# Expert outputs scattered to token rows instead of gathered by the tokens, in a four-layer transformer kernel

## What was changed

Behind the token scatters of a layer, GpSimd scatters 32 columns of 128 numbers (the pair's number, token + 2048 x choice) into a DRAM table of 40 x 128 numbers, `slot_rows`, which was filled with numbers of spare rows from 4096 on. SyncE loads the table as 40 x 128, TensorE transposes it, and VectorE casts it to integers in `row_i`. Each finished block is then scattered by GpSimd from SBUF to `tokens_y`, one row per pair; slots without a pair go to the spare rows. `cmb` loads a batch's 2 x 512 rows with two plain loads on SyncE. MERGE is replaced by another order with the new steps (`xi`, `it`) in the stream of the experts; `xi` stands behind `xt`, `it` at the fourth block. The string is left out here.

```diff
@@ -219,8 +219,9 @@
         slot_i = [sb(f"slot_i{i}", [P, 2, 16], I32) for i in range(2)]
         block_i = [sb(f"block_i{i}", [P, 40], I32) for i in range(2)]
         wblk = {0: Ring([wA[:, 512 * i:512 * i + 512] for i in range(6)] + [res[:, T * i:T * i + T] for i in range(4)]), 1: Ring([wA[:, 1152 * i:1152 * i + 1152] for i in range(3)])}
-        Xs, Ys = ([nc.dram_tensor(f"{n}{i}", (k * P, P), F32, kind="Internal").ap() for i in range(2)]
-                  for n, k in (("slots_x", 40), ("slots_y", NBLK)))
+        Xs, Yt, It = ([nc.dram_tensor(f"{n}{i}", (k * P, c), F32, kind="Internal").ap() for i in range(2)]
+                      for n, k, c in (("slots_x", 40, P), ("tokens_y", 72, P), ("slot_rows", 40, 1)))
+        row_i = [sb(f"row_i{i}", [P, 40], I32) for i in range(2)]
         small = Ring([sb(f"sm{i}", [P, 64])[:, :] for i in range(6)])
         smq = Ring([sb(f"sq{i}", [P, 64])[:, :] for i in range(3)])
         route = sb("route", [P, 3, 16, 8])
@@ -237,7 +238,7 @@
         c3s = [sb(f"c3{b}", [P, 6, 16]) for b in range(NB)]
 
         for n in ("ident", "ones", "blk8", "vecs", "hsel", "ssel", "ohalf", "tril8", "order8", "rt0",
-                  "iota40", "wqk1", "cos1", "sin1", "selq1", "selk1", "wvg1", "wo1", "lp1", "rt1", "la2", "rt2", "rb2"):
+                  "iota40", "rows", "wqk1", "cos1", "sin1", "selq1", "selk1", "wvg1", "wo1", "lp1", "rt1", "la2", "rt2", "rb2"):
             W[n] = sb("w_" + n, list(d[n].shape))
         for n in ("identb", "mdiagT", "selR", "lower", "onesb"):
             W[n] = sb("w_" + n, list(d[n].shape), BF16)
@@ -356,6 +357,10 @@
         idx_done, ids_done, xf_v, bh_v, cb_v = signals("experts_vector", 5)
         xt_sb, xf_a, bh_a, yb_a = signals("experts_scalar", 4)
         xs_zero = signals("slots_zeroed", 1, 16)
+        it_spare = signals("rows_preset", 1, 16)
+        it_put = [signals(f"rows_scattered{b}", 1, 16) for b in range(NB)]
+        it_in = signals("rows_loaded", 1, 16)
+        it_tr, it_done = signals("rows_turned", 1), signals("rows_ready", 1)
         xs_in = [signals(f"slots_filled{b}", 1, 16) for b in range(NB)]
         wb_in = [signals(f"block_weights{i}", 1, 16) for i in range(10)]
         xg_in = [signals(f"block_tokens{i}", 1, 16) for i in range(2)]
@@ -760,6 +765,14 @@
                 m.then_inc(*bd_mm.up(1, k))
                 wblk[1].give((k,), bd_mm.now())
                 tH.give(("h1", k), bd_mm.now())
+
+            def it(lay):
+                u = "it", lay
+                for w in misc.free(*u):
+                    pe.wait_ge(*w)
+                pe.wait_ge(*it_in.at(lay))
+                tr(misc(*u)[:, 0:40], tF(*u)[0:40, 0:P]).then_inc(*it_tr.up(lay))
+                tF.give(u, it_tr.now())
 
             def cmb(lay, b):
                 u = "cmb", lay, b
@@ -1007,7 +1020,7 @@
                 mm(accY(*u), wd3[:, s * P:(s + 1) * P], tH("h3", b, s), s == 0, s == 2).then_inc(*fd3_mm.up(b, s))
                 tH.give(("h3", b, s), fd3_mm.now())
 
-            return dict(ln1=ln1, ln2=ln2, ln3=ln3, qkv0=qkv0, bs=bs, bx=bx, q0=q0, k0=k0, ks0=ks0, rq0=rq0, v0=v0, kn0=kn0, sc=sc, tp=tp, yv=yv,
+            return dict(it=it, ln1=ln1, ln2=ln2, ln3=ln3, qkv0=qkv0, bs=bs, bx=bx, q0=q0, k0=k0, ks0=ks0, rq0=rq0, v0=v0, kn0=kn0, sc=sc, tp=tp, yv=yv,
                         wo0=wo0, rt=rt, rtT=rtT, dsp=dsp, xt=xt, xl=xl, up0=up0, dn0=dn0, gt1=gt1, up1=up1, dn1=dn1, cmb=cmb, rot=rot, ss1=ss1, vg1=vg1,
                         nrm1=nrm1, qk2=qk2, v2=v2, mx=mx, mxT=mxT, ex=ex, pv=pv, tail=tail, pj1=pj1, pj2=pj2,
                         ff2=ff2, fl=fl, fg3=fg3, fu3=fu3, fd3=fd3)
@@ -1348,6 +1361,11 @@
                 dv.wait_ge(*bu_mm.at("u", k))
                 dv.scalar_tensor_tensor(h, h, 0.5, misc("up1", k)[:, 0:384], ALU.mult, ALU.mult).then_inc(*bh_v.up("u", k))
                 misc.give(("up1", k), bh_v.now())
+
+            def it(lay):
+                dv.wait_ge(*it_tr.at(lay))
+                dv.tensor_copy(row_i[lay][:, :], misc("it", lay)[:, 0:40]).then_inc(*it_done.up(lay))
+                misc.give(("it", lay), it_done.now())
 
             def cmb(lay, b):
                 y = [tH("yg", lay, b, k) for k in range(2)]
@@ -1651,7 +1669,7 @@
                     add_x(3, b, accY("y3", b))
                     accY.give(("y3", b), xadd.now())
 
-            return dict(init=init, ln1=ln1, ln2=ln2, ln3=ln3, bm=bm, be=be, bd=bd, bv=bv, bo=bo, bx=bx, q0=q0, k0=k0, ks0=ks0, rq0=rq0,
+            return dict(it=it, init=init, ln1=ln1, ln2=ln2, ln3=ln3, bm=bm, be=be, bd=bd, bv=bv, bo=bo, bx=bx, q0=q0, k0=k0, ks0=ks0, rq0=rq0,
                         kn0=kn0, sc=sc, tp=tp, nz=nz, wo0=wo0, rt=rt, rts=rts, rtT=rtT, dsp=dsp, xl=xl, gt1=gt1, up1=up1, cmb=cmb, clr=clr, rot=rot, ss1=ss1, vg1=vg1,
                         nrm1=nrm1, qk2=qk2, v2=v2, mx=mx, mxT=mxT, tail=tail, cmb1=cmb1, pj2=pj2,
                         ff2=ff2, mk3=mk3, fl=fl, fg3=fg3, fu3=fu3, fd3=fd3)
@@ -1943,19 +1961,26 @@
                             .then_inc(*xs_in[b].up(lay))
                 tH.give(("tok", lay, b), xs_in[b].now())
 
-            def cmb(lay, b):
+            def xi(lay, b):
+                po.wait_ge(*idx_done.at(lay))
+                po.wait_ge(*it_spare.at())
+                po.wait_ge(*l1_in.at())
                 for k in range(2):
-                    u = "yg", lay, b, k
-                    for w in tH.free(*u):
-                        po.wait_ge(*w)
-                    for q in range(10):
-                        po.wait_ge(*ys_out[q].at(lay))
-                    for t in range(4):
-                        i = slot_i[lay][:, k, 4 * b + t:4 * b + t + 1].bitcast(U32)
-                        po.indirect_dma_start(tH(*u)[:, t * P:(t + 1) * P], None, Ys[lay], IndirectOffsetOnAxis(i, 0)) \
-                            .then_inc(*yg_in[b].up(lay))
-
-            return dict(nrm1=nrm1, qk2=qk2, mxT=mxT, xt=xt, cmb=cmb, ln2=ln2, bp=bp, bv=bv, ks0=ks0, clr=clr, rot=rot)
+                    for c in range(4 * b, 4 * b + 4):
+                        i = slot_i[lay][:, k, c:c + 1].bitcast(U32)
+                        po.indirect_dma_start(It[lay], IndirectOffsetOnAxis(i, 0), W["rows"][:, 16 * k + c:16 * k + c + 1], None) \
+                            .then_inc(*it_put[b].up(lay))
+
+            def stored(lay, q):
+                po.wait_ge(*it_done.at(lay))
+                po.wait_ge(*yb_a.at(lay, q))
+                for k in range(4 * q, min(4 * q + 4, NBLK)):
+                    i = row_i[lay][:, k:k + 1].bitcast(U32)
+                    po.indirect_dma_start(Yt[lay], IndirectOffsetOnAxis(i, 0), tH("y", lay, q)[:, k % 4 * P:k % 4 * P + P], None) \
+                        .then_inc(*ys_out[q].up(lay))
+                tH.give(("y", lay, q), ys_out[q].now())
+
+            return dict(nrm1=nrm1, qk2=qk2, mxT=mxT, xt=xt, ln2=ln2, bp=bp, bv=bv, ks0=ks0, clr=clr, rot=rot, xi=xi, st=stored)
 
         def sync(sy):
             def load(names, sig, view=None):
@@ -1976,7 +2001,9 @@
                 load(("blk8", "hsel", "identb", "mdiagT", "selR", "lower", "onesb", "ssel", "tril8", "order8", "rt0"), tabs_in)
                 load(("mwin", "selq0"), tabs_in, True)
                 load(("wo0", "outp0"), wo_in, True)
-                load(("iota40", "wqk1", "cos1", "sin1", "selq1", "selk1", "wvg1", "wo1", "lp1", "rt1", "la2", "rt2", "rb2"), l1_in)
+                load(("iota40", "rows", "wqk1", "cos1", "sin1", "selq1", "selk1", "wvg1", "wo1", "lp1", "rt1", "la2", "rt2", "rb2"), l1_in)
+                for x in It:
+                    sy.dma_start(x.rearrange("(q p) o -> q (p o)", p=P), d["spare"]).then_inc(*it_spare.up())
                 sy.wait_ge(*zeroed.at())
                 for x in Xs:
                     for q in range(10):
@@ -2006,12 +2033,22 @@
                 e = sy.value_load(block_i[lay][0:1, k:k + 1], min_val=0, max_val=7)
                 sy.dma_start(wblk[lay](k), d[f"moe{lay}"][e]).then_inc(*wb_in[k % len(wblk[lay].aps)].up(lay, k))
 
-            def stored(lay, q):
-                n = min(4, NBLK - 4 * q)
-                sy.wait_ge(*yb_a.at(lay, q))
-                sy.dma_start(Ys[lay][T * q:T * q + n * P].rearrange("(g p) c -> p g c", p=P),
-                             tH("y", lay, q)[:, 0:n * P].rearrange("p (g c) -> p g c", g=n)).then_inc(*ys_out[q].up(lay))
-                tH.give(("y", lay, q), ys_out[q].now())
+            def it(lay):
+                for b in range(NB):
+                    sy.wait_ge(*it_put[b].at(lay))
+                for w in tF.free("it", lay):
+                    sy.wait_ge(*w)
+                sy.dma_start(tF("it", lay)[0:40, 0:P], It[lay].rearrange("(q p) o -> q (p o)", p=P)).then_inc(*it_in.up(lay))
+
+            def cmb(lay, b):
+                for q in range(10):
+                    sy.wait_ge(*ys_out[q].at(lay))
+                for k in range(2):
+                    u = "yg", lay, b, k
+                    for w in tH.free(*u):
```

(38 more changed lines are left out.)

## The program it belongs to

```python
logits = x @ router_w.T                       # 2048 tokens x 8 experts
probs = softmax(logits); top_w, top_idx = top_k(probs, 2)
w_te = einsum('tk,tke->te', top_w, one_hot(top_idx, 8))
g = einsum('th,eih->tei', x, gate_w); u = einsum('th,eih->tei', x, up_w)
y = einsum('tei,ehi,te->th', silu(g) * u, down_w, w_te)
```

## Baseline

| what | value |
|---|---|
| time, median of 3 runs | 1308.39 us (1307.84 to 1310.77) |
| the profiled execution's own time | 1302.27 us |
| its span in the profile | 1300.5 us |
| busy: TensorE / VectorE / ScalarE / GpSimd | 1176.2 / 897.7 / 685.0 / 339.9 us |
| gathers of layer 0, first and last start | 332.16 and 390.51 us |
| gathers of layer 1, first and last start | 853.08 and 892.90 us |
| token scatters, first and last start | 154.1 and 534.5 us |

### Its profile

One profiled execution on the slowest core, in us unless ns is written; L12 is line 12 of the kernel. 1 busy time (PEld: TensorE's weight loads), 2 busy tenths in 40 slices (PEclk: granted clock), 3 DMA queues, 4 the chain that ended last, 5 costly groups with the idle time before them and its releaser, 6 DMA issues.

```text
span 1300.5 us, 23824 instructions
## 1 busy us (share of the span) xinstructions
PE 1176.2 (90%) x9238; PEld 694.2 (53%) x9238; DVE 897.7 (69%) x1863; ACT 685.0 (53%) x1672; POOL 339.9 (26%) x349
## 2 busy tenths in 40 slices
PE   8857968889888777999999999988999999999998
PEld 4434555657555554566667666744443323324665
DVE  4688744445677777667667687666578787878476
ACT  3444336766646611556555545445666666666621
POOL 2241370000272207622100122075323431111000
PEclk9968879999989877899999999999999999999999
DMA  8200122442110301442433346321404440001000
GB/s 237 58 1 1 45 89 80 129 124 66 32 46 8 98 1 51 137 122 81 137 95 102 98 142 185 108 61 28 104 3 99 96 105 3 3 2 31 1 9 25
DMA packets 71468, 92.41 MB, mean 71 GB/s; under 512 B 9846, under 2 KB 55670, under 8 KB 69766
## 3 DMA queue, kind: packets, MB, share of 16 engines
q1 hardware_dynamic: 67260, 82.50, 22.6%
q0 software_dynamic: 4096, 8.40, 2.2%
HBM read 62.10 MB, written 28.77 MB: 70 GB/s over the span
## 4 chain that ended last, share of the span: by engine, by line
PE 68%; DVE 12%; POOL 9%; ACT 6%; issue 4%; DMA 1%; SPq 0%; POOLq 0%; ACTq 0%; DVEq 0%
PE psB L433 33%; PE psA L433 28%; PE psB L437 5%; POOL tH L1955 4%; POOL slots_x L1942 3%; ACT pbuf L1717 3%; PE psA L437 2%; DVE mx L1470 1%; DVE st L1178 1%; ACT pbuf L1803 1%; DVE arena L1099 1%; DVE pbuf L1191 1%; DVE pbuf L1199 0%; POOL sq L1921 0%; DVE st L1181 0%
## 5 line engine op out<-in xcount | busy, mean ns | idle before, releaser
L1803 ACT ACTIVATE pbuf<-psA 128x512 f32<-128x512 f32 (+3 forms) x768 | 353.3, 489 | 243.7 <-PE psA L433 238.4
L1470 DVE TENSOR_REDUCE mx<-psA 128x1 f32<-128x512 f32 (+3 forms) x520 | 325.7, 659 | 78.6 <-PE psA L433 76.3
L433 PE MATMUL psA<-arena 64*64 64x128 f32 (+7 forms) x1504 | 155.9, 292 | 6.7 <-DMA arena<-scr1m 3.7
L1717 ACT ACTIVATE pbuf<-psA,st,rq 128x128 f32<-128x128 f32 x256 | 113.7, 464 | 60.9 <-DVE st L1181 60.6
L433 PE MATMUL psB<-pbuf,arena 128*64 128x128 f32 (+4 forms) x1536 | 131.6, 391 | 9.5 <-ACT pbuf L1729 8.2
L433 PEld LDWEIGHTS psA<-arena 64*64 64x64 f32 (+3 forms) x1504 | 83.8, 136 | 62.4 <-ACT pbuf L1803 28.1
L433 PE MATMUL psA<-arena,w 96*128 96x512 bf16 (+4 forms) x320 | 112.1, 400 | 1.8 <-ACT arena L1736 0.9
L433 PE MATMUL psA<-w_mdiagT,w_identb 128*128 128x128 bf16 x512 | 108.8, 221 | 0.0
L1859 POOL CAST arena<-tF 16x512 bf16<-16x512 f32 (+2 forms) x24 | 14.5, 605 | 338.4 <-DVE tF L1479 238.3
L433 PE MATMUL psA<-w,arena 102*128 102x512 bf16 (+5 forms) x272 | 83.7, 338 | 0.7 <-ACT pbuf L1803 0.4
L433 PE MATMUL psB<-xf,wA 128*128 128x128 f32 x564 | 80.9, 284 | 1.7 <-ACT tH L1764 1.7
(11 more groups left out here) (330 smaller groups left out, 2260.6 us busy)
## 6 DMA issues: line engine op xcount, KB each, us to landing
wA<-in_moe SPq DMA_DIRECT2D x39, 576.0 KB, 4.0
wA<-in_moe SPq DMA_DIRECT2D x24, 256.0 KB, 3.2
slots_x<-wA SPq DMA_DIRECT2D x20, 256.0 KB, 3.8
slots_y<-tH SPq DMA_DIRECT2D x18, 256.0 KB, 3.3
res<-in_moe SPq DMA_DIRECT2D x15, 256.0 KB, 3.3
wA<-slots_x SPq DMA_DIRECT2D x15, 256.0 KB, 3.6
arena<-stack1k SPq DMA_DIRECT2D x4, 768.0 KB, 7.5
arena<-stack2k SPq DMA_DIRECT2D x8, 384.0 KB, 7.3
```

The lines of the kernel that those rows point to most:

```text
L433: return pe.matmul(out, lhsT, rhs, start=start, stop=stop, skip_group_check=True)
L1470: dv.tensor_reduce(m[:, t, h:h + c], maxb(lay, b, n)("mx", lay, b, n)[:, 0:c * k].rearrange("p (c k) -> p c k", c=c), AX.X, ALU.max) \
L1717: a = ac.activation(sm[:, k, :], S[:, P * k:P * k + P], ACT.Exp, bias=st[:, 4 + k:5 + k], scale=rq(b)[:, 4 * h + k, kv, x:x + 1], accum_ou ...
L1803: ac.activation(pb(lay, b, s, j)[:, 0:T - q0_], scoreb("ex", lay, b, s, j)[:, 0:T - q0_], ACT.Exp, bias=0.0, scale=1.0) \
```

## A guess before measuring

The prediction took TensorE to bound the kernel almost everywhere, with gains only where it runs dry at the ends of the expert stages. It summed 1308.4 - 23 + 4 = 1289 us, between 1273 and 1304.

## On the chip

The kernel now needs 6.0% more time.

The changed kernel takes 1387.06 us (median of 10 runs, 1381.36 to 1393.02) against 1308.12 us (10 runs, 1300.11 to 1316.74). The ratio is 1.0596, 95% interval 1.056 to 1.0633: slower by 6%. The profiled execution has a span of 1377.1 us, 76.6 us more than before.

A forecast was written before the change was run, and what follows sets the result against it.

The forecast's parts named there:

- gain of 23 us: Ends of both expert stages: 8 of layer 1's 9.8 us idle, 15 of 29 in and behind layer 0's gathers.
- cost of 4 us: GpSimd's in-order queue: norm and maxima work held behind scatters, SyncE's weight loads behind the row table; 4 us.
- 75 us of added GpSimd time: On GpSimd, 64 row-number and 78 output scatters replace 64 gathers: 78 more at some 0.96 us, about 75 us.
- The strongest way to the other side: Layer 1's row scatters before its maxima, and waiting outputs, hold up TensorE 20 us twice: 1325 us; any slowdown over 0.2%: 0.08.
- plain loads did bring the tokens earlier: At the expert stages' ends, the last tokens come some 35 us earlier in each layer, not itself the gain.
- TensorE's idle time around the gathers: Around the gathers ending the expert stages, TensorE idles 10.4 us in layer 0 and 9.8 us in layer 1.

The follow-up runs named there:

- the new order alone: The kernel before with only the changed kernel's program order, stores and gathers as before and no table: 1311.94 us, against 1305.01 us of the kernel before.
- The best placement tried: Changed kernel with all 64 row-number scatters moved to where GpSimd idled and layer 0's table turned later: 1341.70 us, ratio 1.0275 to the kernel before.

## Review

### Why the prediction was wrong

It forecast 1289 us, from a gain of 23 us and a cost of 4 us. The kernel took 1387.06 us. Both terms failed, the second by far more.

**The main cause: the table of row numbers costs about 70 us.** With the table's 64 small scatters left out and everything else of the change kept, the kernel took 1315.78 us, 71.3 us less. With the table added to plain stores and gathers, it took 1381.72 us, against 1311.94 us in the same order without it, 69.8 us more (79.7 us more by the lower times of either). The profiles show the same at a common mark, the start of SyncE's last load of layer 2's maxima, which lies ahead of the last 100 us and their changes of clock: there the two differences are 72.5 and 64.7 us. The prediction had priced everything added at 4 us, on the ground that GpSimd has room while blocks are computed. Its 75 us of added GpSimd time came out (75.8 us); the step from there to 4 us failed. It summed GpSimd's busy time and didn't ask what stands behind the 40 us of scatters in its program order, or who is first to need the table.

- Layer 1: 32 scatters run from 570.4 to 610.6 us, ahead of a 1.28 us add that VectorE and TensorE need. TensorE waited 29.7 us. Moved behind that work alone, they gave 25.4 us back by the medians, 15.1 us at the mark, and held up the next GpSimd piece instead (a wait of 21.2 us). Spread over GpSimd's idle time, in the kernel whose turning of layer 0's table was late already, they gave 35.3 us back (1377.00 to 1341.70 us; 32.2 us at the mark), with all 32 still issued.
- Layer 0: TensorE had to turn the table before going on, and waited 28.9 us. The scatters took 41 us to issue, and the last one landed 12.0 us after its start. With the turning placed some six blocks later the kernel took 1377.00 us, only 10.1 us less, within the overlap of the intervals: loads of weights and tokens beside the small scatters landed in 12.2 and 11.5 us instead of 3.1 and 3.3, and TensorE waited for tokens (14.5 us) and for ScalarE's copies (11.0 us). The Trainium skill, page "DMA: Bandwidth & Descriptors", section "Specifications", says that for transfers below 512 bytes the DMA engine does a read-modify-write; this case's trace agrees in direction, with 7.9 us to land for rows of 4 bytes against 2.2 us for rows of 512. No run here varied the size alone.
- The clock: in the two holes the granted clock fell (0.52 and 0.59 on average there). Up to layer 2's last load of maxima, at 1271.5 us, TensorE spent 8.6 us more on almost the same instructions (1090.1 against 1081.5 us). Another 6.9 us fall behind it (2.3 us of them with the new order alone too), where the granted clock was 0.83 from 1290 to 1320 us with TensorE busy throughout. That part isn't tied to the holes: the kernel without the table's scatters has no such holes and had a granted clock of 0.66 from 1220 to 1260 us. With 61.2 us more idle time these are the 76.6 us by which the span grew.

**The strongest way to the other side was the right mechanism for layer 1, mis-sized and given too small a chance.** The prediction gave 0.08 to any slower time, and in its worst case GpSimd's in-order queue held TensorE up by half of one layer's row scatters, 20 us, twice. In layer 1 VectorE waited 37.6 us of the 40 us of scatters and TensorE 29.7 us. In layer 0 it was another step: TensorE waited for the table itself, whose last scatter took 12 us to land. That landing, the slowed loads and the clock weren't in the sum.

**The gain of 23 us wasn't there.** The gathers did lie on the chain of waits, and plain loads did bring the tokens earlier: without the table's scatters, all eight loads of layer 0 were issued by 352 us, where the gathers had run until 393 us. That step was right. The step from there to time was wrong. VectorE used layer 0's last batch at 397.5 us and never waited for its rows, against 400.4 us with gathers in the same order and 393.6 us in the kernel before. In the engines' fixed orders attention work stands between the four combines, and it set their pace. Over both layers VectorE had waited only 3.5 us for gathered rows in the kernel before. TensorE's idle time around the gathers (10.4 and 9.8 us) was taken for idle time because of them. In the new order it is 10.8 and 6.4 us with gathers and 10.9 and 6.5 us with plain loads. The new way for the outputs, with its table free, took 1315.78 us against 1311.94 us in the same order, within the spread of the latter (1299.83 to 1321.17); at the mark ahead of the last 100 us the two are 1.3 us apart.

**What stays open.** The best placement tried is 25.9 us above the kernel without row scatters; its long waits are in layer 0 (16.1 us for tokens, 12.0 us for ScalarE's copies). How much of that is the 4-byte rows, how much their number, and how much that they all go to one table of 20 KB wasn't separated. Why the granted clock fell in busy stretches near the end isn't known either.

### What to carry to other kernels

Price work that is added to an in-order engine by what stands behind it in program order and by its first reader, not by the engine's idle share: 40 us of scatters on a GpSimd that was 26% busy cost 30 us of TensorE in one piece. Before counting on a transfer's removal, look at how long its reader waits for it (here 3.5 us), not at how long it runs or whether the chain passes through it. A small side table isn't small if it is written by indirect transfers: each costs its issue time, and its reader waits for the last one's landing. Where two kernels differ by little, compare their profiles at a mark behind the change: here one profile spent 17.6 us more than another in its last 100 us, at a lower granted clock, far behind the change.

### What the runs showed of the hardware

- An indirect scatter of 128 rows takes GpSimd 0.96 us and 0.30 us more to the next one, for rows of 4 bytes as of 512 bytes; the median landing was 7.9 us for the small rows and 2.2 us for the large ones.
- Beside small scatters, SyncE's queue moved 3.69 MB at 39.1% of the DMA engines' time, against 7.01 MB at 33.9% in the kernel before and 6.31 MB at 29.3% beside scatters of 512-byte rows, all from 190 to 262 us. The Trainium skill, page "DMA: Bandwidth & Descriptors", section "SWDGE vs HWDGE vs iDMA", says that each DMA engine takes its internal queues in turn, those fed by GpSimd and those fed by SyncE; the late loads fit that, though no run here shows the turns themselves.
- With TensorE nearly without work from 225 to 254 us its granted clock averaged 0.52, and 0.97 in the busy stretch from 254 to 300 us. In a kernel without that hole it averaged 0.66 from 1220 to 1260 us with TensorE busy for all 40 us.
